# Graph attention, layer 1: the end of attention two quads behind, between maxima and larger branch, and the merge behind that branch

### What does this kernel compute?

```python
x = _layernorm(x + L0(x, L0_gnn_input, adj, L0_gnn_weight))
x = _layernorm(x + L1(x, adj, L1_gnn_W, L1_gnn_a))

# L0
scores = jnp.where(adj > 0, jnp.einsum('md,de,ne->mn', xx_anchor, weight, input), NEG_PAD)
return jax.nn.softmax(scores / 0.07, axis=1) @ input

# L1
h = input @ W
s1, s2 = h @ a1, h @ a2
e = jax.nn.leaky_relu(s1[:, None] + s2[None, :], negative_slope=0.01)
attention = jax.nn.softmax(jnp.where(adj > 0, e, NEG_INF), axis=1)
return attention @ h
```

### Which lines change?

In each turn of layer 1 VectorE now runs: maxima, the end of attention of the quad two behind, larger branch, merge. acc of layer 1 has three slots of its own, which ScalarE fills ahead of the quad's turns, no longer behind those of the quad before; it writes the rows out three quads behind. One signal (`s_rstd[1]`), given behind the merge, serves the refilling of acc and the writing of rows. The running maximum is kept as the maximum of mnew in s1col, beside s1 and SLOPE*s1 which ScalarE writes in layer 0; the three differences are one operation of 12 columns, and the copy of mnew comes behind the signal. The diff without renamed calls and semaphore declarations:

```diff
@@ -95,6 +95,7 @@
         branch = spare(0, 2 * Q * TE).rearrange("p (b g e) -> p b g e", b=2, g=Q)
         Y = spare(1, K2 * Q * G).rearrange("p (k g i) -> p k g i", k=K2, g=Q)
         onesx = spare(2, P)
+        acc1 = spare(3, 3 * Q * (D + 1)).rearrange("p (o g d) -> p o g d", o=3, g=Q)
         occ = sb("occ", [P, Q, C], BF16)
         present = sb("present", [P, Q, C], BF16)
         prefix = sb("prefix", [P, Q, C], BF16)
...
@@ -153,7 +153,7 @@
         xsum = sb("xsum", [P, NQ])
         xmean = sb("xmean", [P, 1])
         hrow = sb("hrow", [P, 2, Q, HW])
-        s1col = sb("s1col", [P, NQ, Q])
+        s1col = sb("s1col", [P, NQ, 3, Q])
         x1_all = sb("x1_all", [P, NQ, Q, D])
         feat_all = x1_all[:, :, :, :].rearrange("p q g d -> p (q g d)")[:, 0:C * D]
...
@@ -443,14 +443,23 @@
                 act.wait_ge(s_mean, 1)
                 nc.scalar.mul(mean0[:, 0:D], ps_X[:, 0:D], 1.0 / real_rows).then_inc(s_meanc, 1)
 
-            def sums_from_mean(layer, q, odd):
+            def sums_from_mean(q, odd):
                 if at_least(q, 2):
-                    act.wait_ge(s_att[layer], moved(act, q, -1))
+                    act.wait_ge(s_att, moved(act, q, -1))
                 elif q == 1:
-                    act.wait_ge(s_mg[layer], 2)
-                mean = mean0 if layer == 0 else mean1
-                nc.scalar.copy(acc[0:G, odd, :, :], mean[0:G, :].unsqueeze(1).to_broadcast([G, Q, D + 1])
-                               ).then_inc(s_init[layer], 1)
+                    act.wait_ge(s_mg[0], 2)
+                nc.scalar.copy(acc[0:G, odd, :, :], mean0[0:G, :].unsqueeze(1).to_broadcast([G, Q, D + 1])
+                               ).then_inc(s_init[0], 1)
+
+            def sums_from_mean1(q):
+                slot = q % 3 if isinstance(q, int) else within(act, q % 3, 0, 2)
+                if at_least(q, 3):
+                    act.wait_ge(s_rstd[1], moved(act, q, -2))
+                    apart(act)
+                elif q == 2:
+                    act.wait_ge(s_mg[1], 2)
+                nc.scalar.copy(acc1[0:G, bass.ds(slot, 1), :, :].rearrange("i o g d -> i (o g) d"),
+                               mean1[0:G, :].unsqueeze(1).to_broadcast([G, Q, D + 1])).then_inc(s_init[1], 1)
 
             def queries(q):
                 act.wait_ge(s_pre, q + 1)
...
@@ -599,8 +608,9 @@
                     mine = slice(2 * half, 2 * half + 2)
                     nc.scalar.copy(hrow[0:G, odd, mine, 0:D], hx[:, :, 0:D])
                     nc.scalar.copy(hrow[0:G, odd, mine, D + 1:D + 2], hx[:, :, D:D + 1])
-                    last = nc.scalar.copy(s1col[0:G, bass.ds(r, 1), mine].rearrange("i o g -> i (o g)"),
-                                          hx[:, :, D + 1:D + 2].rearrange("i g o -> i (g o)"))
+                    for branch_of, scale in ((1, 1.0), (2, SLOPE)):
+                        last = nc.scalar.activation(s1col[0:G, bass.ds(r, 1), branch_of, mine].rearrange("i o g -> i (o g)"),
+                                                    hx[:, :, D + 1:D + 2].rearrange("i g o -> i (g o)"), ACT.Copy, scale=scale)
                 last.then_inc(s_hc, 1)
 
             def quad0(q, odd):
...
@@ -676,23 +685,21 @@
                               ).then_inc(s_out[odd], 16)
 
             def quad1(q, odd):
+                sums_from_mean1(q)
                 lo, hi = turns(act, q)
                 with act.Fori(lo, hi) as t:
                     turn1(t)
-                if below(q, NQ - 1):
-                    sums_from_mean(1, moved(act, q, 1), 1 - odd)
-                if at_least(q, 2):
-                    rows_normalized(1, moved(act, q, -2), odd)
-                    store_output(moved(act, q, -2), odd)
+                if at_least(q, 3):
+                    rows_normalized(1, moved(act, q, -3), 1 - odd)
+                    store_output(moved(act, q, -3), 1 - odd)
 
             act.wait_ge(s_st, 16 * NQ)
             differences(1)
             in_quads(act, quad1)
             weights_turned(1, end)
-            rows_normalized(1, NQ - 2, (NQ - 2) % 2)
-            store_output(NQ - 2, (NQ - 2) % 2)
-            rows_normalized(1, NQ - 1, (NQ - 1) % 2)
-            store_output(NQ - 1, (NQ - 1) % 2)
+            for r in range(NQ - 3, NQ):
+                rows_normalized(1, r, r % 2)
+                store_output(r, r % 2)
             for odd in range(2):
                 act.wait_ge(s_out[odd], 16 * (NQ // 2))
...
@@ -980,21 +988,23 @@
 
             def maxima1(t, q):
                 at = slot_of(dve, t)
-                s1 = s1col[0:G, bass.ds(q, 1), :].rearrange("i o g -> i (o g)")
+
+                def of_quad(n):
+                    return s1col[0:G, bass.ds(q, 1), n, :].rearrange("i o g -> i (o g)")
+
                 greatest(1, t)
-                nc.vector.tensor_tensor(mrun[0:G, :], mrun[0:G, :], tmax[0:G, :], ALU.max)
-                dve.drain()
-                nc.vector.tensor_tensor(msum[0:G, :], s1, mrun[0:G, :], ALU.add)
+                nc.vector.tensor_tensor(msum[0:G, :], of_quad(1), tmax[0:G, :], ALU.add)
                 dve.drain()
                 nc.vector.scalar_tensor_tensor(out=mnew[0:G, :], in0=msum[0:G, :], scalar=SLOPE, in1=msum[0:G, :],
                                                op0=ALU.mult, op1=ALU.max)
                 dve.drain()
-                nc.vector.tensor_tensor(part(at, 0), mold[0:G, :], mnew[0:G, :], ALU.subtract)
-                nc.vector.tensor_tensor(part(at, 1), s1, mnew[0:G, :], ALU.subtract)
-                nc.vector.scalar_tensor_tensor(out=part(at, 2), in0=s1, scalar=SLOPE, in1=mnew[0:G, :],
-                                               op0=ALU.mult, op1=ALU.subtract)
-                dve.drain()
-                nc.vector.tensor_copy(mold[0:G, :], mnew[0:G, :]).then_inc(s_max[1], 1)
+                nc.vector.tensor_tensor(mnew[0:G, :], mnew[0:G, :], of_quad(0), ALU.max)
+                dve.drain()
+                nc.vector.tensor_tensor(nd[0:G, at, :].rearrange("i o (n g) -> i (o n) g", n=3),
+                                        s1col[0:G, bass.ds(q, 1), :, :].rearrange("i o n g -> i (o n) g"),
+                                        mnew[0:G, :].unsqueeze(1).to_broadcast([G, 3, Q]), ALU.subtract).then_inc(s_max[1], 1)
+                dve.drain()
+                nc.vector.tensor_copy(of_quad(0), mnew[0:G, :])
 
             def larger_branch(t):
                 dve.wait_ge(s_branch, t + 1)
...
@@ -1006,42 +1016,62 @@
                 at = slot_of(dve, within(dve, t - 1, 0, TT + 1))
                 dve.wait_ge(s_pv[layer], t + 1)
                 for g in range(Q):
-                    here = acc[0:G, bass.ds(at_acc, 1), g, :].rearrange("i o d -> i (o d)")
+                    here = (acc if layer == 0 else acc1)[0:G, bass.ds(at_acc, 1), g, :].rearrange("i o d -> i (o d)")
                     last = nc.vector.scalar_tensor_tensor(
                         out=here, in0=here, scalar=alpha[0:G, at, g:g + 1].rearrange("i o g -> i (o g)"),
                         in1=ps_O[0:G, g // 2, (g % 2) * (D + 1):(g % 2 + 1) * (D + 1)], op0=ALU.mult, op1=ALU.add)
                 last.then_inc(s_mg[layer], 1)
 
-            def quad_turns(layer, q, odd):
+            def quad_turns0(q, odd):
                 nc.vector.memset(mrun[0:G, :], LEAST)
-                if layer == 1:
-                    nc.vector.memset(mold[0:G, :], SLOPE * LEAST)
                 lo, hi = turns(dve, q)
                 dve.drain()
-                dve.wait_ge(s_init[layer], q + 1)
+                dve.wait_ge(s_init[0], q + 1)
                 apart(dve)
                 with dve.Fori(lo, hi) as t:
-                    if layer == 0:
-                        maxima0(t)
-                    else:
-                        maxima1(t, q)
+                    maxima0(t)
                     later = within(dve, ((t - lo) + 31) // 32, 0, 1)
-                    merge(layer, t, later if odd else within(dve, 1 - later, 0, 1))
-                    if layer == 1:
-                        larger_branch(t)
-
-            def attended(layer, q, odd):
-                dve.drain()
-                nc.vector.reciprocal(rden[0:G, :], acc[0:G, odd, :, D:D + 1].rearrange("i g o -> i (g o)"))
+                    merge(0, t, later if odd else within(dve, 1 - later, 0, 1))
+
+            def quad_turns1(q, odd):
+                lo, hi = turns(dve, q)
+                dve.drain()
+                with dve.Fori(lo, hi) as t:
+                    maxima1(t, q)
+                    if at_least(q, 2):
+                        ended(q, odd)
+                    larger_branch(t)
+                    later = within(dve, ((t - lo) + 31) // 32, 0, 1)
+                    slot = within(dve, (later + moved(dve, q, 2)) % 3, 0, 2)
+                    dve.wait_ge(s_init[1], moved(dve, q, 1))
+                    apart(dve)
+                    merge(1, t, slot)
+                if at_least(q, 2):
+                    dve.drain()
```

(66 more changed lines are left out.)

### What did one profiled run look like?

How to read it: one execution, slowest core, us unless ns; L and a number is a source line. 1 busy time by engine, 2 the same in 40 slices (tenths; PEclk the granted TensorE clock), 3 DMA queues, 4 the chain that set the end, 5 groups by cost and what they waited for, 6 DMA issues and landing times.

```text
span 815.6 us, 11747 instructions
## 1 busy us (share of the span) xinstructions
PE 324.8 (40%) x1866; PEld 278.1 (34%) x1867; DVE 501.3 (61%) x1427; ACT 337.8 (41%) x906; POOL 401.1 (49%) x475
## 2 busy tenths in 40 slices
PE   0025051452444434436355353463335345334422
PEld 0025041452333423325244243352234344334422
DVE  4465706788786876758788683333155565565563
ACT  0011033354453350615435346244265665675553
POOL 3006545755746557373666654600755355445442
PEclk9998556665656656565665665665576656655656
DMA  9999999999999999989899422201323223223266
GB/s 267 216 218 221 220 241 238 223 230 227 224 236 236 225 217 226 213 207 207 186 222 227 117 61 59 57 23 45 71 62 74 53 55 83 45 62 84 48 61 59
DMA packets 45663, 123.27 MB, mean 151 GB/s; under 512 B 7934, under 2 KB 32686, under 8 KB 38318
## 3 DMA queue, kind: packets, MB, share of 16 engines
q0 software_dynamic: 19328, 99.46, 58.5%
q1 hardware_dynamic: 17668, 16.53, 7.2%
q10 hardware_dynamic: 8618, 6.76, 2.7%
HBM read 190.03 MB, written 9.96 MB: 245 GB/s over the span
## 4 chain that ended last, share of the span: by engine, by line
DMA 32%; DVE 23%; issue 13%; DVEq 11%; PE 7%; ACT 6%; POOL 5%; ACTq 3%; POOLq 0%; SPq 0%
DMA table<-hrow 19%; DMA xT_sb<-in_xT 5%; DVE scan_buf L899 5%; DMA scan_buf<-in_adjT 4%; DVEq L900 3%; POOL st_rows L420 3%; DVE tmax L968 3%; ACT scan_buf L518 2%; DMA st_mask<-in_adjT,idx_m 2%; DMA st_rows<-table,idx_h 2%; DVE occ L902 2%; DVE y L1042 2%; DVE stats L1047 1%; DVEq L1034 1%; PE ps_S L784 1%
## 5 line engine op out<-in xcount | busy, mean ns | idle before, releaser
L899 DVE TENSOR_TENSOR scan_buf<-scan_buf 128x5488 bf16<-128x5488 bf16 (+2 forms) x84 | 153.3, 1826 | 25.8 <-DMA scan_buf<-in_adjT 21.4
L420 POOL DMA_INDIRECT st_rows<-table,idx_h x128 | 121.3, 948 | 49.2 <-issue 36.2
L376 POOL DMA_INDIRECT st_rows<-in_feat,idx_f x112 | 119.7, 1069 | 41.6 <-issue 29.9
L385 POOL DMA_INDIRECT st_mask<-in_adjT,idx_m x112 | 108.7, 971 | 41.3 <-issue 29.9
L968 DVE TENSOR_REDUCE tmax<-ps_S 110x4 f32<-110x1024 f32 x28 | 34.3, 1225 | 111.7 <-PE ps_S L785 57.5
L340 POOL DMA_DIRECT2D scan_buf<-in_adjT x56 | 31.5, 586 | 129.9 <-DVE occ L902 126.5
L763 PE MATMUL ps_O<-V,probT 128*110 x480 | 77.7, 329 | 21.2 <-ACT probT L527 21.0
L763 PEld LDWEIGHTS ps_O<-V,probT 128*110 128x110 f32 x480 | 71.6, 220 | 26.4 <-issue 26.4
L854 PE MATMUL ps_S<-ident,scan_buf 128*110 128x128 f32 x120 | 29.3, 426 | 114.3 <-ACT scan_buf L661 114.3
L751 PE MATMUL ps_T<-ident,prob 110*128 110x110 f32 x240 | 51.2, 394 | 49.9 <-ACT prob L503 48.3
L854 PEld LDWEIGHTS ps_S<-ident,scan_buf 128*110 128x110 f32 x120 | 23.1, 210 | 118.1 <-ACT scan_buf L661 99.5
(11 more groups left out here) (145 smaller groups left out, 802.0 us busy)
## 6 DMA issues: line engine op xcount, KB each, us to landing
scan_buf<-in_adjT POOLq DMA_DIRECT2D x56, 1347.5 KB, 19.8
masks<-fill ACTq DMA_DIRECT2D x16, 220.0 KB, 11.1
fill<-masks SPq DMA_DIRECT2D x16, 220.0 KB, 2.6
x_all<-in_feat SPq DMA_DIRECT2D x1, 3136.0 KB, 14.7
table<-hrow SPq DMA_DIRECT2D x14, 223.4 KB
xT_sb<-in_xT SPq DMA_DIRECT2D x14, 220.0 KB, 32.4
xres<-in_x SPq DMA_DIRECT2D x14, 220.0 KB
out_x<-xn ACTq DMA_DIRECT2D x14, 220.0 KB
```

Of the source, the lines that this page charges most:

```text
L376: pool.indirect_dma_start(out=st_rows[:, 0, u, 0:D], out_offset=None, in_=feat, in_offset=bass.IndirectOffsetOnAxis(idx_f[:, u:u + 1].bitc ...
L385: pool.indirect_dma_start(out=st_mask[:, u, :], out_offset=None, in_=adjT, in_offset=bass.IndirectOffsetOnAxis(idx_m[:, u:u + 1].bitcast(U ...
L420: pool.indirect_dma_start(out=st_rows[:, 1 - h, u, :], out_offset=None, in_=table, in_offset=bass.IndirectOffsetOnAxis(idx_h[:, h, u:u + 1 ...
L899: nc.vector.tensor_tensor(units[:, :, 0:keep], units[:, :, 0:keep], units[:, :, w - keep:w], ALU.max)
```

### How long did it take before?

| | before |
|---|---|
| time, median of 3 | 815.09 us (806.45 to 815.09) |
| profiled execution | 817.31 us, span 815.6 us |
| busy: VectorE, GpSimd, ScalarE, TensorE | 501.3, 401.1, 337.8, 324.8 us |
| granted TensorE clock, mean | 0.645 |
| first maxima of layer 1 (quads 0, 1, 2) start at | 586.84, 598.49, 613.64 us |
| maxima of the last two quads of layer 1 start at | 768.95, 784.06 us |
| chain that ended last | DMA 32%, DVE 23%, issue 13%, DVEq 11%, PE 7%, ACT 6%, POOL 5% |

### What happened to the run time?

Faster: a run takes 3.3% less time than it did.

The changed kernel takes 786.99 us (median of 10 runs, 780.65 to 790.9), the kernel before 814.83 us beside it (806.45 to 821.71). The ratio is 0.9672, with a 95% interval of 0.9623 to 0.9721: 3.3% faster. The forecast was 797 us, within 788 to 807; the ratio applied to the 815.09 us of the first three runs gives 788.4 us, just inside the range, and the median of all ten lies 1.0 us under its lower end.

A forecast was written before the change was run, and what follows sets the result against it. Layer 1's quad, paced by VectorE at 15.53 us, was to take 13.7, with VectorE's sum 12.9 and ScalarE's and GpSimd's loops close; gains of 16.5 and 4 less costs of 1.7 and 1 net 17.8 us: 797 us, range 788 to 807.

The forecast's parts named there:

- VectorE's work moves into the shadow of the exponentials: In layer 1, the 5.9 us end of attention per quad moves into VectorE's wait for ScalarE's exponentials, 3.2 us.
- The merge has to move as well: VectorE's merge in layer 1, 1.12 us and hidden before, was expected to stand in the open.
- The shorter maxima: Behind layer 1's maxima, one dependent step and two parallel ones drop out, estimated at 0.55 us.
- A quad of 13.7 us: Predicted period of each layer 1 quad, against 15.53 us before.
- VectorE's own sum: Maxima and differences 2.5, end 6.1, branch 1.3, merge 1.2, loop and registers 1.8: 12.9 us per quad.
- ScalarE's loop: Exponentials over values, Y and rows to turned weights, 3.0 us issue included: about 13.0 us, refilled sums about 0.5 more.
- the gathers: GpSimd's last gather ends 11.1 us after the values' copy; with some 2.7 us landing, it holds Y back a little.
- The gain in sum: Nine quads of 1.8 us give 16.5, first quads 4; costs 1.7 behind the last quad, about 1 in layer 0; net 17.8.
- The tail: Behind the last quad, quad 12's end waits for older rows following Y, delaying the last merge by 1.7 us.
- The way to slower: The late single signal behind the merge queues ScalarE's refilling, weights, sums and merge; period 1 us longer, 826 us.

### Why was the prediction right in its direction and short in its size?

The main cause of the 3.3%: before the change VectorE set the pace of layer 1, one quad in 15.53 us, and the end of attention (division, residual, statistics), 5.9 us of its work per quad, stood in the open. In the same quad, between the differences and the arrival of ScalarE's exponentials, there were 3.7 us in which VectorE did only the merge, 1.1 us, and waited for the rest. The change puts the end of attention there. With that one block put back behind the merge, and all the rest of the change kept, VectorE waited 3.4 to 3.8 us per quad for the exponentials again; a quad took 16.35 us instead of 13.25, and the kernel 820.6 us against 787.0 for the changed kernel and 811.9 for the kernel before beside it.

**VectorE's work moves into the shadow of the exponentials: right.** Forecast was that 3.2 us of the end of attention vanish in the wait for the exponentials and that the merge comes out into the open. In layer 1 the larger branch had waited 23.1 us in all and waits 6.9 now; the merge had waited 19.5 us and waits 0.1. By quad, the place of the end of attention brings 3.1 us (16.35 with the end put back, 13.25 changed), and the rest of the change costs 0.8 (16.35 against 15.53 before), which leaves the 2.3 us gained. That the 0.8 us are the merge's 1.12 us and its registers less the shorter maxima is a reading that no run took apart.

**The merge has to move as well: right, though the forecast only counted its cost.** With the merge left between the maxima and the end of attention a quad took 15.25 us, against 15.53 before and 13.25 changed, because the merge waited 2.3 us for TensorE's sums ahead of everything behind it.

**The shorter maxima: right in size, small in effect.** One dependent step and two parallel ones less were estimated at 0.55 us. The stretch behind the maxima reduction up to the signal went from 1.6 to 1.8 us in most quads (2.1 in the last) down to 1.1 to 1.3. With three operations and the later signal put back, layer 1 took 206.3 us against 204.4, and the times could not be told apart.

**A quad of 13.7 us: wrong, 13.25 measured. This is the step that missed.** The forecast took VectorE's own sum as 12.9 us and ScalarE's loop, 13.0 us plus 0.5 for the new slot, as the bound, and gave the gathers only a little. ScalarE is no such bound: with half of the gathers left out and VectorE's quads written out, six quads ran in 12.01 to 12.06 us with ScalarE's code unchanged. The mis-sized term is the way from the end of its rows to the turned weights: 3.0 us of issue, counted as fixed, with 0.5 added for the refilling of the sums. Measured in the changed kernel it is 2.96 us (quad 9) with the refilling of 0.63 us inside, which had stood ahead of the rows before, so 0.5 + 0.6 us of the 13.5 were not there. What binds are two other loops of nearly the same length. One is VectorE's own. With half of the gathers, quads 4 to 9, which run in a hardware loop with the quad's number in registers, took 13.2 to 14.15 us, 13.5 on the mean, and with their code written out 12.3 on the mean; the 12.9 us of the forecast did not tell the two kinds apart. The other is the gathers': quad 11 took 13.29 us with all eight and 12.02 with four. Relieving one of them alone brought 0.1 us per quad (gathers halved: 13.14), which is too small to be sure of, or 0.3 (quads written out: 12.95), relieving both 0.8 (12.44).

**The gain in sum: 17.8 us forecast, 24.4 measured in layer 1.** The terms: quads 3 to 11 brought 20.5 us instead of 16.5, the first three 5.7 instead of 4. Quad 12 brought 2.3 us more, which were lost again behind the last quad, with 1.8 us besides, for which the forecast had 1.7. The 1 us expected from two more small ScalarE copies per quad in layer 0 cannot be seen under a scatter of layer 0 of 14 us between executions. The medians differ by 27.8 us; the interval of the ratio gives 22.7 to 30.7 us of 814.83, which holds the 24.4 us of layer 1 alone, so nothing beyond layer 1 is shown.

**The tail: right.** The gathers of a turn past the end, which nobody uses, start behind the values of quad 12 and hold the last Y: from that quad's copy to V to the last Y it was 20.3 us before and 21.1 after, though the quad between had become shorter. ScalarE only waited longer for them, 7.55 us instead of 3.70. With four gathers instead of eight in each turn it was 13.4 us, and that wait was gone. Then the end of quad 12 waited for the rows of quad 10, and the last merge came 30.7 us behind that copy to V instead of 28.7.

**The way to slower** (ScalarE's refilling of the sums, signalled late, makes weights, sums and merge queue up) did not come: the merge waited 0.1 us in all of layer 1.

### What carries over to other kernels?

Where the engine that sets the pace waits for another's result in every round, look for work of its own from an earlier round that fits into that wait, and check in the same step what stood in the wait before: the merge had to be moved too, or 2.0 of the 2.3 us gained per quad would have gone (15.53 us before, 13.25 changed, 15.25 with the merge left in its place). When the wait is full, the register work and the loop overhead of that engine come onto the path, and the next loop is close behind: here relieving one of two bounds brought 0.1 or 0.3 us per quad and both together 0.8. A gain ahead of a fixed wait at the end, such as a prefetch past the last turn, is not received for the last round.

### What was not expected of the hardware?

**The same work costs more in a hardware loop with its index in registers, and the more so the less else holds the engine up.** In the changed kernel with half of the gathers the six quads of the hardware loop took 13.2 to 14.15 us and the written-out ones from quad 10 on 12.02 to 12.32 us; quad 3, also written out, took 13.05. With VectorE's code written out as well, the same six took 12.01 to 12.88 us. What the loop and what the registers cost was not told apart. Before the change, the loop's quads took 15.34 to 15.78 us and the written-out ones behind them 15.11 to 15.27.

**A gather of GpSimd that begins during the larger branch is held until that is over.** Timeline of the changed kernel:

```profile
621.45 1.23 DVE L1012 TENSOR_TENSOR prob<-scan_buf 110x1024 f32<-110x1024 f32 x1
621.51 2.01 POOL L420 DMA_INDIRECT st_rows<-table,idx_h  x1 [0.81 <-POOL idx_h L416]
622.60 1.12 DVE L1020 SCALAR_TENSOR_TENSOR scan_buf<-scan_buf,alpha,ps_O 110x129 f32 x4
...
623.82 0.94 POOL L420 DMA_INDIRECT st_rows<-table,idx_h  x1 [0.30 <-issue]
```

The gather takes 2.01 us in place of 0.94 and ends 0.84 us behind the end of the larger branch, while the merge, which reads PSUM, runs over it without more delay. It happened to ten gathers of the changed kernel (1.28 to 2.02 us), all begun during a larger branch; an eleventh, begun 0.95 us into one, took 1.10. In the kernel before, and in the one with the end put back behind the merge, no gather begins during a larger branch, and none is held like this. In sum the 128 gathers of layer 1 took 130.0 us instead of 121.3. This lengthens the gathers' loop by up to 1.1 us in such a turn; how much of it reaches the quad was not measured.

The Trainium skill, page "SBUF — State Buffer", section "SBUF: two separate sides", says that VectorE and GpSimd share a pair of ports; whichever starts first, a VectorE instruction with two SBUF inputs or a GpSimd operation that reads SBUF, has it for its whole length, and the other one waits. For the order above the trace agrees: the larger branch has two inputs from SBUF and holds the gather, which takes its indices from SBUF (2.01 us against 0.94), and the merge, with ps_O as one input, does not. For the other order it does not agree: a gather that began at 662.25 us, 0.13 us ahead of a larger branch, took 0.97 us and the branch 1.23, though they ran side by side.
